# Two transformer layers with routed experts: the first group of expert granules made of full ones only, row filling moved from the start to the join, first statistics moved ahead of the weight splits

**Trace summary.** How to read it: one execution, slowest core, us unless ns; L and a number is a source line. 1 busy time by engine, 2 the same in 40 slices (tenths; PEclk the granted TensorE clock), 3 DMA queues, 4 the chain that set the end, 5 groups by cost and what they waited for, 6 DMA issues and landing times.

```text
span 1682.2 us, 49569 instructions
## 1 busy us (share of the span) xinstructions
PE 1515.0 (90%) x13520; PEld 1263.1 (75%) x13521; DVE 1241.0 (74%) x3792; ACT 1083.7 (64%) x2493; POOL 1166.4 (69%) x1673
## 2 busy tenths in 40 slices
PE   1999999999999779999469999999999978999980
PEld 1688888888878577888447877777777758999980
DVE  4788888888888755555257888888888876555544
ACT  3577777778777646666337777778777765554540
POOL 4347777777777767777535788888888876766660
PEclk9999999999999989999779999999999998999995
DMA  7112222221212133332322232222322212332219
GB/s 213 57 45 69 62 65 68 59 70 56 70 56 69 39 86 97 96 93 83 89 75 62 80 87 77 86 82 79 89 75 84 78 59 75 95 87 85 78 52 299
DMA packets 129279, 139.91 MB, mean 83 GB/s; under 512 B 24179, under 2 KB 115711, under 8 KB 129184
## 3 DMA queue, kind: packets, MB, share of 16 engines
q1 hardware_dynamic: 111008, 103.96, 21.9%
q0 software_dynamic: 18176, 34.79, 6.3%
HBM read 48.18 MB, written 42.88 MB: 54 GB/s over the span
## 4 chain that ended last, share of the span: by engine, by line
PE 61%; issue 11%; DVE 8%; POOL 6%; ACT 5%; SPq 4%; DMA 3%; DVEq 1%; POOLq 0%; ACTq 0%
PE ps L848 9%; PE ps L862 8%; PE ps L984 8%; PE ps L823 8%; PE ps L1006 5%; PE ps L821 5%; POOL back_dram L619 3%; DVE neg_max L1140 3%; SPq L419 3%; PE ps L994 3%; PE ps L912 2%; PE ps L884 2%; PE ps L896 2%; PE ps L873 1%; POOL rstd L533 1%
## 5 line engine op out<-in xcount | busy, mean ns | idle before, releaser
L656 ACT ACTIVATE probs<-ps 128x512 f32<-128x512 f32 x768 | 454.7, 604 | 140.5 <-PE ps L848 129.6
L1140 DVE TENSOR_REDUCE neg_max<-ps 128x4 f32<-128x512 f32 x768 | 505.7, 683 | 23.7 <-PE ps L823 20.0
L576 POOL TENSOR_SCALAR_AFFINE_SELECT probs<-probs 128x512 f32<-128x512 f32 x512 | 320.0, 639 | 155.7 <-ACT probs L656 149.3
L823 PE MATMUL ps<-kz,q_stack 96*128 96x512 f32 x768 | 421.8, 553 | 0.0
L619 POOL DMA_INDIRECT back_dram<-probs x312 | 305.6, 980 | 135.2 <-issue 118.8
L848 PEld LDWEIGHTS ps<-q_stack,kz 128*128 128x128 f32 x2048 | 332.4, 191 | 54.9 <-ACT probs L656 11.6
L848 PE MATMUL ps<-q_stack,kz 128*128 128x256 f32 (+1 forms) x2048 | 357.9, 277 | 3.0 <-ACT probs L656 1.6
L568 POOL DMA_INDIRECT rows_dram<-x_row,row_at x256 | 261.5, 1022 | 54.1 <-issue 45.8
L862 PE MATMUL ps<-probs,v_pad 128*32 128x256 f32 (+1 forms) x4096 | 220.2, 333 | 4.1 <-POOL probs L576 4.1
L821 PE MATMUL ps<-mask_b,ident_b 128*128 128x512 bf16 x512 | 201.3, 393 | 15.1 <-DMA kz<-halves 8.3
L1006 PE MATMUL ps<-w_down,probs 128*128 x1248 | 173.5, 282 | 14.9 <-ACT probs L746 13.2
(11 more groups left out here) (183 smaller groups left out, 3166.2 us busy)
## 6 DMA issues: line engine op xcount, KB each, us to landing
kz<-halves SPq DMA_DIRECT2D x768, 32.0 KB
q_stack<-halves SPq DMA_DIRECT2D x192, 128.0 KB
probs<-rows_dram SPq DMA_DIRECT2D x156, 130.0 KB
y_back<-back_dram SPq DMA_DIRECT2D x64, 128.0 KB, 2.1
probs<-back_dram SPq DMA_DIRECT2D x16, 512.0 KB, 5.5
back_dram<-probs POOLq DMA_INDIRECT x312
rows_dram<-x_row,row_at POOLq DMA_INDIRECT x256, 2.4
out<-X SPq DMA_DIRECT2D x8, 512.0 KB, 6.1
```

Source lines behind the costliest of these rows:

```text
L576: nc.gpsimd.affine_select(out=view, in_=view, compare_op=ALU.is_ge, fill=0.0, base=0, pattern=[[0, SLOTS], [1, P]], channel_multiplier=-1) ...
L656: nc.scalar.activation(dst, ps[:, BT[u % 2], :].rearrange("p (c q) -> p c q", q=SEQ if kind < 2 else P), ACT.Exp, scale=SCALE)\
L823: nc.tensor.matmul(bank, q_stack[0:96, b.ring, g, qt * P:(qt + 1) * P], kz[0:96, b.ring, g * SLOTS:(g + 1) * SLOTS, kt * P:(kt + 1) * P], ...
L1140: nc.vector.tensor_reduce(neg_max[:, b.ring, (0, 1, 1)[kind], (0, 0, 1)[kind], g * SLOTS:(g + 1) * SLOTS], ps[:, BS[u % 3], :].rearrange(" ...
```

**Old kernel.**

| what | before |
|---|---|
| time, median of three runs | 1680.09 us (1675.21 to 1682.04) |
| profiled execution: its own time | 1684.34 us |
| profiled execution: span from first to last instruction | 1682.2 us |
| mean granted TensorE clock | 0.960 |
| busy TensorE matmul / weight load | 1515.0 us (90%) / 1263.1 us (75%) |
| busy VectorE / ScalarE / GpSimd | 1241.0 / 1083.7 / 1166.4 us |
| TensorE's share of the chain that ended last | 61% |
| L994, transposes of the hidden rows, four in each granule | 624 in all, 95.4 us |
| a 128 KB load, issue to landing, median (`y_back`) | 2.1 us |
| DMA busy share, mean rate | about a third at most in most of the span, 83 GB/s |

**Reference program.**

```python
x = L0_attn_encodings                                   # 32 x 256 x 128
x = x + _L0_attn_ref(_layernorm(x), W, b, out_W, out_b) # 16 heads of 8, causal, fill -10000
x = x + _L0_ffn_ref(_layernorm(x), gate, W1, b1, W2, b2)# top 2 of 8 experts, relu, hidden 256
x = x + _L1_attn_ref(_layernorm(x), qkv_w, qkv_b, out_w, out_b)
x = x + _L1_ffn_ref(_layernorm(x), gate, w0, w1, wo)    # top 2 of 8, silu(x w0) * (x w1), hidden 256
```

**Modification.** The first part takes only full granules: 45 of them, which 26 batches are bound to give. What the experts have left over, full or not, goes with the rows of the last six batches into a second part of 27, so that there are 72 granules for each layer. The spare rows that pad a region are no longer written at its head at the start. They are written behind its last row, once its end is known: GpSimd makes them in a slot of `x_row` in step 7, slot 10, of the drain, and the sync engine writes them with eight DMAs (nine in the first layer) just ahead of the load of granule 17, which waits for them. The tables take 20 operations each in place of 17. At the start, VectorE takes the statistics of batch 0 before it splits the weights; the clearing of `kz` and its rows of ones is done for one ring slot at first, and for the two others during batches 0 and 1.

```diff
 GRANULE = 256
 TOKENS = 32 * SEQ
 EARLY = 26
-GRANULES_A = ((EARLY * 512 + 8 * 255) // GRANULE)
-GRANULES_B = (((32 - EARLY) * 512 + 8 * 255) // GRANULE)
-GRANULES = GRANULES_A + GRANULES_B
+GRANULES = 72
+GRANULES_A = -((8 * 255 - EARLY * 512) // GRANULE)
+GRANULES_B = GRANULES - GRANULES_A
 UNROLL = 12
 STRIDE = GRANULE + TOKENS
 ROW = D + 2
...
@@ -79,11 +79,11 @@
         self.sixth = self.least // UNROLL if loop is None else loop + least // UNROLL
 
 
-def pipeline(eng, count, deepest, slots, work, also=None, unroll=RING, done=0):
-
-
-
-    first = deepest
+def pipeline(eng, count, deepest, slots, work, also=None, unroll=RING, done=0, static=0):
+
+
+
+    first = max(deepest, static)
     while (count - first) % unroll:
         first += 1
...
@@ -125,7 +125,7 @@
         def after_combine(at, slot):
             attention(lambda back: at(back + 1), slot, at(0))
         pipeline(eng, count, 8 + layer, ATTN_SLOTS, after_combine if layer else shifted, with_attention)
-        pipeline(eng, GRANULES, 8, 1, feed_forward, unroll=UNROLL, done=len(turns))
+        pipeline(eng, GRANULES, 8, 1, feed_forward, unroll=UNROLL, done=len(turns), static=LAST_STATIC + 1)
     last()
 
...
@@ -374,9 +376,6 @@
             sp.wait_ge(w_split, 2)
             load_up(raw_up, w["up"][0][0], up_in)
             load_down(0)
-            sp.wait_ge(spare_ok, 1)
-            for k in range(EXPERTS + 1):
-                sp.dma_start(rows_dram[k * STRIDE:k * STRIDE + GRANULE, :].rearrange("(p t) c -> p t c", t=TILES), spare[:, :, :]).then_inc(filled, 16)
 
             def sp_queries(b, part):
...
@@ -403,8 +402,8 @@
                     if b.exists:
                         after(sp, S["qk_hi_ok"], b, 1, 1, base)
                         after(sp, S["st_ps"], at_ring, UNITS, UNITS, base)
-                        if b.least == 0:
-                            sp.wait_ge(kz_zero, 1)
+                        if layer == 0 and b.least < RING:
+                            sp.wait_ge(kz_zero, b.least + 1)
 
...
@@ -426,7 +425,6 @@
                 sp.wait_ge(table_ok, 2 * layer + 1)
                 for r in range(RING):
                     sp.wait_ge(rows_sent[r], 64 * (TURNS[r] * layer + (EARLY - r + RING - 1) // RING))
-                sp.wait_ge(filled, 16 * (1 + EXPERTS))
 
                 def granule(at, slot):
                     b = at(0)
@@ -438,6 +436,14 @@
                         if b.least == LAST_STATIC:
                             for r in range(RING):
                                 sp.wait_ge(rows_sent[r], 64 * TURNS[r] * (layer + 1))
+                            sp.wait_ge(spare_ok, layer + 1)
+                            if layer == 0:
+                                sp.dma_start(rows_dram[SPILL:SPILL + GRANULE, :].rearrange("(p t) c -> p t c", t=TILES), spare[:, :, :]).then_inc(filled, 16)
+                            sp.wait_ge(starts_ok, layer + 1)
+                            for k in range(EXPERTS):
+                                at_row = sp.value_load(starts[0:1, k:k + 1], min_val=0, max_val=SPILL)
+                                sp.dma_start(rows_dram[bass.ds(at_row, GRANULE), :].rearrange("(p t) c -> p t c", t=TILES), spare[:, :, :]).then_inc(filled, 16)
+                            sp.wait_ge(filled, 16 * (1 + EXPERTS * (layer + 1)))
                             sp.wait_ge(table_ok, 2 * layer + 2)
                         if back.exists:
                             sp.wait_ge(written[back.ring], (granule_turn(back, layer) + 1) * 32)
@@ -446,7 +452,7 @@
                             sp.sem_inc(sp_passed)
                         base_row = sp.value_load(tables[0:1, 0, bass.ds(b.number, 1)], min_val=0, max_val=SPILL)
                         sp.dma_start(xs[:, b.six, :, :], rows_dram[bass.ds(base_row, GRANULE), :].rearrange("(p t) c -> p t c", t=TILES)).then_inc(xs_in[b.six], 16)
-                pipeline(sp, GRANULES, UNROLL, 1, granule, unroll=UNROLL)
+                pipeline(sp, GRANULES, UNROLL, 1, granule, unroll=UNROLL, static=LAST_STATIC + 1)
 
                 if layer == 0:
 
...
@@ -478,6 +484,7 @@
                 ins.then_inc(pool_chain, 1)
                 pool.wait_ge(pool_chain, done[0])
 
+            nc.gpsimd.memset(kz[0:96, 0, :, :].bitcast(F32), 0.0).then_inc(kz_zero, 1)
             nc.gpsimd.memset(minus_half[:, :, :], -0.5)
             link(nc.gpsimd.memset(ident[:, :], 0.0))
...
@@ -514,12 +520,9 @@
             nc.gpsimd.affine_select(out=neg_max[:, :, 1, 2, :], in_=neg_max[:, :, 1, 2, :], compare_op=ALU.not_equal, fill=3e38,
                                     base=-(P - 1), pattern=[[0, RING], [0, HEADS]], channel_multiplier=1).then_inc(masks_ok, 1)
             for e in range(EXPERTS):
-                ins = nc.gpsimd.memset(expert_rows[:, :, e:e + 1], float(STRIDE // P * e + GRANULE // P))
+                ins = nc.gpsimd.memset(expert_rows[:, :, e:e + 1], float(STRIDE // P * e))
             ins.then_inc(lanes_ok, 1)
 
-            for r in range(RING):
-                ins = nc.gpsimd.memset(kz[0:96, r, :, :].bitcast(F32), 0.0)
-            ins.then_inc(kz_zero, 1)
             pool.wait_ge(masks_ok, 3)
             nc.gpsimd.tensor_copy(mask_b[:, :], mask)
             nc.gpsimd.tensor_copy(ident_b[:, :], ident[:, :]).then_inc(causal_ok, 1)
@@ -609,6 +612,8 @@
                         pool.sem_inc(pool_passed)
                         nc.gpsimd.tensor_tensor(tiles(b0), tiles(b0), b_out[:, layer, :].unsqueeze(1).broadcast_to([P, TILES, D]),
                                                 ALU.add).then_inc(S["b_ok"], 1)
+                        if layer == 0 and b0.least < RING - 1:
+                            nc.gpsimd.memset(kz[0:96, b0.least + 1, :, :].bitcast(F32), 0.0).then_inc(kz_zero, 1)
 
                 def feed_forward(at, slot):
...
@@ -620,7 +625,13 @@
                                                          in_=y_row[:, b.ring, t, :], in_offset=None,
                                                          bounds_check=PICKS * TOKENS - 1, oob_is_err=False).then_inc(written[b.ring], 16)
 
-                return attention, lambda k, e: None, lambda step, slot: None, feed_forward
+                def table(step, slot):
+                    if step == 7 and slot == 10:
+                        pool.wait_ge(rows_sent[RING - 1], 64 * TURNS[RING - 1] * (layer + 1))
+                        nc.gpsimd.memset(spare[:, :, :], 0.0).then_inc(spare_zero, 1)
+                        pool.wait_ge(spare_zero, layer + 1)
+                        nc.gpsimd.memset(spare[:, :, D + 1:D + 2], 1.0).then_inc(spare_ok, 1)
+                return attention, lambda k, e: None, table, feed_forward
 
             run(pool, BATCHES, [parts(0), parts(1)], lambda: None)
...
@@ -629,9 +640,11 @@
         def _(act):
             act.wait_ge(consts_dve, 1)
             act.wait_ge(masks_ok, 2)
-            for r in range(RING - 1):
-                ins = nc.scalar.activation(kz[96:P, r, :, :], one_rows[96:P, :].unsqueeze(2).broadcast_to([32, HEADS, SEQ]), ACT.Copy)
-            ins.then_inc(kz_ok, 1)
+
+            def key_ones(r):
+
+                nc.scalar.activation(kz[96:P, r, :, :], one_rows[96:P, :].unsqueeze(2).broadcast_to([32, HEADS, SEQ]), ACT.Copy).then_inc(kz_ok, 1)
+            key_ones(0)
 
             def norm_t_hi(b, base):
 
@@ -688,6 +701,8 @@
                             act.wait_ge(rows_sent[past.ring], (turns_before(past, layer) + 1) * 64)
                         elif layer and b5.least < RING:
                             act.wait_ge(rows_sent[b5.ring], TURNS[b5.ring] * 64)
+                        if layer and b5.least == RING - 1:
+                            act.wait_ge(filled, 16 * (1 + EXPERTS))
                         for t in range(TILES):
                             ins = nc.scalar.activation(x_row[:, b5.ring, :, t, 0:D], one_tile(b5, t).unsqueeze(1).broadcast_to([P, PICKS, D]), ACT.Identity, bias=row_shift[:, t:t + 1], scale=rstd[:, 1, t:t + 1])
                         ins.then_inc(R["xn_ok"], 1)
@@ -700,6 +715,8 @@
                         for t in range(2):
                             ins = nc.scalar.activation(halves[:, b0.ring, t, :], ps[:, BA, t * SEQ:(t + 1) * SEQ], ACT.Identity, bias=b_qk[:, layer, t:t + 1])
                         ins.then_inc(S["qk_hi_ok"], 1)
+                        if layer == 0 and b0.least < RING - 1:
+                            key_ones(b0.least + 1)
                     if slot == 7 and b2.exists:
 
...
@@ -805,8 +822,6 @@
                         g, kind = u // 3, u % 3
                         qt, kt = (0, 1, 1)[kind], (0, 0, 1)[kind]
                         if u == 0:
-                            if b.least == 0 and layer == 0:
-                                pe.wait_ge(kz_ok, 2)
                             stacks_done(pe, b, layer)
 
                         if u >= 3:
@@ -836,6 +851,8 @@
                     if b.exists:
                         g, kind = u // 3, u % 3
                         if u == 0:
```

(56 more changed lines are left out.)

**Forecast.** TensorE was taken as the limit in the experts' stages, handling granules one after the other, padded or not. Terms -33 - 6 + 15 + 2 = -22 us gave 1658 us, between 1645 and 1672 us.

**Effect.** Faster: a run takes 0.58% less time than it did.

| what | before | after |
|---|---|---|
| time, median (six runs of each) | 1680.88 us | 1669.64 us |
| ratio, 95% interval | | 0.9942 (0.992 to 0.9964) |
| span of the profiled execution | 1682.2 us | 1671.4 us |
| mean granted TensorE clock | 0.960 | 0.950 |
| L994 / L1010, transposes of the hidden rows | 624 | 576 |

The kernel became 0.6% faster, 11 us, where 22 us had been forecast. TensorE had 27.4 us less to do and the span fell by 10.8 us, so TensorE stands idle for 16.6 us more.

A forecast was written before the change was run, and what follows sets the result against it.

The forecast's parts named there:

- Six granules fewer in each layer, 33 us: Experts' stages: six granules fewer per layer, at 2.67 us in layer one and 2.86 in layer two, save 33 us.
- The 2.86 us taken for layer two: Experts' stage of layer two: cost of one granule on TensorE, from its transposes coming 56 times in 40 us.
- A gain of 6 us at the start: Start: earlier statistics and no nine fills before attention's stack DMAs, which still stand behind input and weight loads; 6 us gained.
- The join at 15 us: Attention to experts: late fills hold granule 17's load; TensorE waits about 9 us in layer one, 6 in layer two.
- the 647 us assumed: Join of layer one: attention's last rows sent and spare rows made, so fills can begin, at about 647 us.
- It was put at 650 us: Join of layer one: the moment at which TensorE wants granule 17, 650 us.
- the strongest way to the other side: Fills wait for addresses, land 3 us later, clock falls: join 20 us per layer, start gives nothing, 1689 us; slower 0.04.
- 2 us for the longer tables: Tables and first batches: three more operations per table and the clearing moved into the first batches cost 2 us.
- The other terms: All but the join: granules taken away -33 us, start -6 us, longer tables and moved clearing +2 us.
- The 0.9 us for each fill in the prediction: Join: time of each spare-row fill on the sync queue, so that eight take 7.2 us.

**Why the prediction was wrong: the wait ahead of granule 17.**

The main cause of the outcome is the block of eight spare-row fills (nine in layer one) that the change puts ahead of the load of granule 17. TensorE waits there 13.5 us in layer one and 10.0 us in layer two, and with its slow restart the join of attention and experts costs 13.8 + 13.1 = 26.9 us, over two thirds of the 37 us that the rest of the change gives. With the fills alone moved behind, to granule 23, these waits are gone and the kernel takes 1643.7 us, 26 us less than as changed and 37 us less than before. With each fill done twice the waits become 22.5 and 18.6 us, and the kernel takes 1689.9 us.

Point by point:

- **Six granules fewer in each layer, 33 us: right.** Between granules 19 and 77 of layer one the kernel before needs 156.02 / 58 = 2.69 us for each, the changed one 139.49 / 52 = 2.68 us; in layer two it is 2.99 us before and after. Six of each are 34 us, and the stretches behind the join became 16.5 and 18.2 us shorter. The 2.86 us taken for layer two came from a count of transposes in a 40 us window, whose edges are worth a granule; the distance between the first and the last one is the better measure.
- **A gain of 6 us at the start: right in kind, its size known only roughly.** Granule 0 comes 4.4 us earlier in the changed kernel's trace, and 5.2 to 7.1 us earlier in those of the three runs that changed nothing but the fills. The stack DMAs do stand behind the loads of inputs and weights, as the prediction said: ScalarE begins to write their operands 11.8 us earlier (16.53 us in place of 28.28), their issue begins at 22.4 us, right behind that of the weight loads. The part of it that the change names first, statistics ahead of the weight splits, gave nothing that stands out: with the statistics put back, attention's first matmul on the stacks begins 0.33 us later, where it scatters over 1.9 us in the three runs that leave the start alone. What remains is the nine fills that left this queue, and the clearing of `kz` in three pieces; they were not taken apart.
- **The join at 15 us: the step that failed, 26.9 us measured.** The mechanism was seen: fills that begin late hold the load of granule 17, and TensorE waits for it. The terms put its arrival at 659 us, and it came at 657.0, in part by luck, as the spare rows were ready 3.9 us sooner than the 647 us assumed and the stretch behind them was 1.6 us longer. What was mis-sized is the wait, by the moment at which TensorE wants the granule. It was put at 650 us, 3 us after the spare rows. But the transposes taken for those of granule 17 were granule 18's; granule 17's stood at 647.0 us, and in the changed kernel, which is 3.6 us ahead by then, TensorE is idle from 643.5 us. The spare rows are ready at 643.15 us, since GpSimd gets to them only after a row of scatters, which it issues one behind the other, every 1.29 us. So there was 0.4 us of slack in layer one where 3 us were counted, and 13.9 us of fills, landing and load against 12.3. That makes 13.5 us of wait, not 9. In layer two the spare rows are ready at 1436.95 us, TensorE wants granule 17 at 1441.05 and gets it at 1451.05: 10.0 us of wait, not 6, a figure for which the prediction names no row.
- **The restart was left out of the sum.** The prediction names a falling clock, but only for the strongest way to the other side. After the wait the granted clock is low (0.72 in layer one from 657 to 665 us, 0.64 in layer two from 1451 to 1459). In layer two TensorE is busy for 7.79 of these 8 us, yet granule 18 comes 5.96 us after granule 17, where 3.0 us is the pace. In all, the join costs 3.1 us more than the wait in layer two (13.1 against 10.0) and 0.3 us more in layer one (13.8 against 13.5); there the kernel before was slow too, with 7.1 us for the two granules from 17 to 19, where 5.4 us is the pace.
- **2 us for the longer tables: not isolated.** In layer two the changed kernel loses 1.9 us between granules 7 and 10, where operations of the second table run; no run took that apart, nor the 2 us that it gains between the layers.

The other terms were -33 - 6 + 2 = -37 us. The run with the fills out of TensorE's way shows the same, 1643.7 - 1681.2 = -37.5 us (the kernel before, measured beside that run, took 1681.2), so the sum was spoiled by the join; the smaller terms are confirmed only together. The joins of 13.8 and 13.1 us lie about midway between the 7.5 us each that were summed and the 20 us that the prediction named as the strongest way to the other side.

What a fill costs is told by two runs. With the address loaded into a register between one fill and the next they follow each other every 1.10 us; with all addresses loaded ahead, every 0.52 us. A load of an address thus costs 0.58 us on the path: 0.27 us of it is the load instruction itself, the rest is register work behind it. The Trainium skill, "DMA: Bandwidth & Descriptors", section "Latency and other measured facts", gives a floor of about 600 ns for a `tensor_load`; the 0.58 us agree with it if this register work is counted in, the 0.27 us alone lie below it. Loading them ahead shortened the waits by only 2.7 and 3.4 us: in layer one the first of the eight then lands 2.0 us after its issue and the last one 3.7 us, where the last one of the changed kernel takes 1.8 us.

The 0.9 us for each fill in the prediction is 8.11 us, the time that the nine fills of the kernel before take at the start, divided by nine. These have fixed addresses, and eight of them follow each other every 0.50 us:

```profile
26.42 3.95 SPq L379 DMA_DIRECT2D rows_dram<-spare  x8
```

The first alone takes the other 4.1 us. So the 0.9 us was a mean of two unlike things, and it was luck that it came near the 1.10 us of a fill with its address load.

**What to carry to other kernels.**

Work that is put on an issuing queue costs what its consumer lacks in slack at that very spot: read from the trace when the consumer runs dry (the end of its last work, not the start of its next one) and count its units from the first. Where a wait guards only some of the later items, let it stand ahead of the first item that needs it: here six granules later, for 26 us. Work that is moved earlier gains next to nothing while the DMAs that it feeds stand in a queue behind other loads, as the statistics did here.

**What the runs showed of the hardware.**

**A GpSimd memset held a VectorE cast.** In the kernel before, the cast of the weights takes 8.61 us from 7.83 us on; in the changed one, with the same operands, 0.67 us. In the kernel before, the timeline has one GpSimd row over this stretch:

```profile
5.75 10.40 POOL L521 MEMSET kz<- 96x4096 f32 x3
```

The cast ends at 16.44 us, just after the last of these three memsets in a row at 16.15; the copy ahead of the cast, from 7.68 us, is held as well and ends at 16.23. With the statistics put back behind the casts, but the clearing of `kz` in three pieces, it takes 0.35 us at 8.20 us: the order on VectorE has no part in it. The Trainium skill, "SBUF — State Buffer", section "Who interferes with whom", says that copies and casts of VectorE can take a port pair that GpSimd uses too, and that the one who comes second is blocked for the other's whole instruction; these rows agree with it.

**TensorE after a wait.** In the windows from 1441 to 1459 us of the changed kernel (columns: us, then busy us and count of TensorE, its weight loads, VectorE, ScalarE, GpSimd, then clock, DMA share, GB/s) the granted clock is lower while TensorE waits for granule 17, and still low when it works again:

```profile
1441.00:1451.00 10.00, 0.05 (x1) 0.00 (x0) 0.48 (x1) 0.00 (x0) 1.19 (x2) 0.61 0.33 105
1451.00:1459.00 8.00, 7.79 (x43) 7.40 (x44) 2.14 (x4) 2.52 (x8) 1.94 (x2) 0.64 0.44 117
1459.00:1500.00 41.00, 41.00 (x360) 41.00 (x359) 23.90 (x42) 20.72 (x56) 27.06 (x28) 1.00 0.32 91
```

The two transposes at the head of a granule take 0.69 us at 1451.05 us, right behind the wait, with a granted clock of 0.50 (1.2 GHz), and 0.38 us again for the next granule at 1457.01 us, at 1.00 (2.4 GHz). Without the wait, in the run with the fills moved, the clock is 1.00 from 1425 to 1500 us.
